# Entry into an attention loop: a column score and a row tile moved, unread products thinned, a sum of weights made earlier

## The edit

In the stretch ahead of the loop the fourth column score comes after row tile n = 21, no longer right behind the third, and the stretch ends with row tile 22; row tile 23 is made inside the first step of the first unit, behind its first column score, and the order of that step's products changes. The unread products go from 29 to 27 and are spread otherwise (one in some tiles, three in the last). The sums of absolute output weights move from tiles 16 to 19 to tiles 10 to 13. On Pool, `next_q` is cut into `marked_q` and `rounded_q`; for the first of them the next values' copy and the additions of output weights come between the two. In all later units Pool's order is as before.

```diff
--- before.py
+++ after.py
@@ -595,7 +595,7 @@
                 pool.tensor_scalar(YP[:, 0], y, 0.0, 1e6, ALU.max, ALU.min).then_inc(sem("guard_step"), 1)
                 pool.tensor_scalar(YN[:], y, 0.0, -1e6, ALU.min, ALU.max).then_inc(sem("guard_step"), 1)
 
-            def next_q(i):
+            def marked_q(i):
 
                 pool.tensor_copy(YC[:], YQ[:, i]).then_inc(sem("yc_done"), 1)
                 pool.wait_ge(sem("yc_done"), i * 2 - 1)
@@ -604,6 +604,9 @@
                 pool.tensor_scalar(FIN[:], YC[:], 0.0, 0.0, ALU.mult, ALU.add).then_inc(sem("guard_step"), 1)
                 pool.wait_ge(sem("guard_step"), i * 3)
                 pool.tensor_tensor(YP[:, 0], YP[:, 0], YN[:], ALU.add).then_inc(sem("guarded"), 1)
+
+            def rounded_q(i):
+
                 pool.wait_ge(sem("qs_loaded"), i * (2 * QS_SEM))
                 pool.wait_ge(sem("finite_done"), i * 2 + len(EARLY))
                 pool.sem_inc(sem("qp_free"), 1)
@@ -615,17 +618,20 @@
             pool.sem_inc(sem("norm_done"), 2)
             group_v(0, 0, 0, True)
             pool.wait_ge(sem("ys_done"), len(PROJ))
-            next_q(1)
+            marked_q(1)
             group_v(1, 1, 1, True)
             pool.wait_ge(sem("abso_done"), 1)
             for n, (a, b) in enumerate(((0, 1), (2, 3), (0, 2))):
                 if n == 2:
                     pool.wait_ge(sem("abso_done"), 3)
                 pool.tensor_tensor(RAWO[:, a], RAWO[:, a], RAWO[:, b], ALU.add).then_inc(sem("abso_done"), 1)
+            rounded_q(1)
             scaled_output()
+
             def two_units(i):
                 group_v(i * 2, (i & 3) * 2, 0, False)
-                next_q(i + 1)
+                marked_q(i + 1)
+                rounded_q(i + 1)
                 group_v(i * 2 + 1, (i & 3) * 2 + 1, 1, False)
                 halves_pair(i - 1, i & 1)
 
@@ -1773,6 +1779,19 @@
                     if s == CHAIN and left == 2 * MAXT:
                         maxima(U + 1, 1 - par)
                     blocks = 1 if first or left < 2 * MAXT else 2
+                    if first and s == 0:
+                        cols(0)
+                        for c in range(CH):
+                            score_rows(MAXT + AHEAD - 1, 1, 1, AHEAD - 1, c, False)
+                        cols(1)
+                        cols(2)
+                        rows(0, 0)
+                        rows(0, 1)
+                        cols(3)
+                        weigh(U, par, s, first, blocks, 0)
+                        rows(1, 0)
+                        rows(1, 1)
+                        continue
                     cols(0)
                     rows(0, 0)
                     rows(0, 1)
@@ -1788,14 +1807,17 @@
                     weigh(U, par, s, first, blocks, blocks - 1)
                     between(U, s)
 
+            SUMS = 10
             pe.wait_ge(sem("qs_loaded"), QS_SEM)
             pe.wait_ge(sem("kf_loaded"), KS_SEM)
-            for n in range(MAXT + AHEAD):
+            for n in range(MAXT + AHEAD - 1):
                 if n == MAXT + AHEAD - 3:
                     pe.wait_ge(sem("mt_done"), 1)
                     pe.wait_ge(sem("ks_ones"), 16 * LANES * 3)
-                    for j in range(REP):
+                    for j in range(REP - 1):
                         score_cols(0, 0, j)
+                if n == MAXT + AHEAD - 2:
+                    score_cols(0, 0, REP - 1)
                 if n == MAXT:
                     pe.wait_ge(sem("qs_loaded"), QS_SEM * 2)
                     pe.wait_ge(sem("kn_loaded"), KS_SEM)
@@ -1806,12 +1828,12 @@
                 if n < KT:
                     project(len(PROJ) - 1, (n,))
                 elif n < MAXT + AHEAD - 3:
-                    busy(2 if n < MAXT else 1)
+                    busy(3 if n == MAXT + AHEAD - 4 else 2 if n % 2 == 0 and not SUMS <= n < SUMS + KT or n > MAXT else 1)
                 if n == MAXT + 1:
                     pe.wait_ge(sem("ys_done"), len(PROJ))
                     maxima(0, 0)
-                if MAXT <= n < MAXT + KT:
-                    k = n - MAXT
+                if SUMS <= n < SUMS + KT:
+                    k = n - SUMS
                     pe.wait_ge(sem("abso_done"), 4)
                     ins = pe.matmul(PS[:, 6, P * k:P * k + P], ONES[:], RAWO[:, 0, P * k:P * k + P], start=True, stop=True)
                     if k == KT - 1:
```

## The computation

```python
def bitnet_linear(x, weight, scale_param):
    s = jnp.maximum(jnp.mean(jnp.abs(weight), axis=1), 1e-08)
    y = jnp.einsum('bsi,oi->bso', x, jnp.sign(weight / s[:, None]))
    y = y * (s * scale_param)[None, None, :]
    return jnp.nan_to_num(y, nan=0.0, posinf=1000000.0, neginf=-1000000.0)
q, k, v = (bitnet_linear(hidden, w, sc) for w, sc in ...)   # 32 query heads, 8 key heads of 16
scores = jnp.einsum('bhqd,bhkd->bhqk', q, k) / np.sqrt(16)
out = jnp.einsum('bhqk,bhkd->bhqd', jax.nn.softmax(scores, axis=-1), v)
return bitnet_linear(out, o_weight, o_scale)
```

## Baseline

| | us |
|---|---|
| runs, median of 3 (lowest, highest) | 704.18 (703.11, 707.70) |
| profiled execution, its own time | 703.36 |
| its span in the trace | 701.6 |
| TensorE matmul busy | 662.1 (94%) |
| VectorE busy | 576.5 (82%) |
| ScalarE busy | 392.6 (56%) |
| Pool busy | 210.7 (30%) |
| all 256 row maxima, VectorE | 305.3 (1220 ns each) |
| mean granted TensorE clock | 0.98 |

### Its profile

How to read it: one execution, slowest core, us unless ns; L and a number is a source line. 1 busy time by engine, 2 the same in 40 slices (tenths; PEclk the granted TensorE clock), 3 DMA queues, 4 the chain that set the end, 5 groups by cost and what they waited for, 6 DMA issues and landing times.

```text
span 701.6 us, 12083 instructions
## 1 busy us (share of the span) xinstructions
PE 662.1 (94%) x4441; PEld 386.4 (55%) x4441; DVE 576.5 (82%) x775; ACT 392.6 (56%) x729; POOL 210.7 (30%) x212
## 2 busy tenths in 40 slices
PE   2896999999999999999999999999999999997986
PEld 1685888787888886443333333333333333444764
DVE  6899777616876788969999999999999999682885
ACT  2342332202332133248888888888888888766442
POOL 2534233102320122511204141140414112063596
PEclk9999999999999999969999999999999999999988
DMA  8811633302200034411122121201112110000011
GB/s 294 185 31 54 168 106 113 87 1 75 76 1 0 1 100 121 99 46 47 43 62 55 32 49 32 50 18 40 30 33 48 32 45 6 10 25 9 1 46 75
DMA packets 24366, 41.13 MB, mean 59 GB/s; under 512 B 8160, under 2 KB 9504, under 8 KB 23800
## 3 DMA queue, kind: packets, MB, share of 16 engines
q1 hardware_dynamic: 24312, 40.40, 21.4%
HBM read 25.42 MB, written 2.22 MB: 39 GB/s over the span
## 4 chain that ended last, share of the span: by engine, by line
PE 72%; DVE 14%; issue 6%; ACT 4%; POOL 3%; DMA 1%; POOLq 0%; DVEq 0%; ACTq 0%
PE PS L1601 22%; PE PS L1616 20%; PE PS L1445 5%; PE PS L1447 5%; PE PS L1446 5%; PE PS L1582 4%; PE PS L1552 3%; DVE sb_XN L1031 2%; ACT sb_PR L910 2%; PE PS L1629 2%; PE PS L1570 1%; DVE sb_N L1076 1%; DVE sb_HF L1129 1%; DVE sb_UU L1123 1%; ACT sb_HH L785 1%
## 5 line engine op out<-in xcount | busy, mean ns | idle before, releaser
L1209 DVE TENSOR_REDUCE sb_MX<-PS 128x1 f32<-128x1024 f32 x256 | 305.3, 1220 | 18.7 <-PE PS L1582 14.9
L910 ACT ACTIVATE sb_PR<-PS 128x512 f32<-128x512 f32 x512 | 275.6, 600 | 56.3 <-PE PS L1601 37.3
L1582 PE MATMUL PS<-sb_KS,sb_QS 48*128 48x512 f32 x448 | 167.3, 448 | 0.0
L1616 PE MATMUL PS<-sb_PR,sb_VS 128*32 128x256 f32 (+1 forms) x1856 | 160.2, 417 | 0.1
L1601 PE MATMUL PS<-sb_QS,sb_KS 50*128 50x512 f32 x448 | 156.8, 444 | 1.1 <-ACT sb_PR L910 0.7
L1601 PEld LDWEIGHTS PS<-sb_QS,sb_KS 50*128 50x128 f32 x448 | 65.7, 184 | 89.0 <-ACT sb_PR L910 67.8
L1616 PEld LDWEIGHTS PS<-sb_PR,sb_VS 128*32 128x32 f32 x1856 | 36.6, 108 | 78.5 <-issue 51.6
L1445 PE MATMUL PS<-sb_XNH,sb_WH 128*128 128x512 f32 x176 | 69.5, 395 | 2.5 <-DVE sb_XNL L1041 1.6
L1582 PEld LDWEIGHTS PS<-sb_KS,sb_QS 48*128 48x128 f32 x448 | 67.5, 184 | 3.2 <-DVE sb_MX L1209 3.0
L1446 PE MATMUL PS<-sb_XNL,sb_WH 128*128 128x512 f32 x176 | 69.2, 393 | 0.0
L1447 PE MATMUL PS<-sb_XNH,sb_WL 128*128 128x512 f32 x176 | 69.1, 392 | 0.0
(11 more groups left out here) (199 smaller groups left out, 999.9 us busy)
## 6 DMA issues: line engine op xcount, KB each, us to landing
sb_QS<-sb_QP SPq DMA_DIRECT2D x96, 64.0 KB, 2.3
sb_P<-in_p SPq DMA_DIRECT2D x22, 256.0 KB, 2.8
sb_S<-in_s SPq DMA_DIRECT2D x22, 256.0 KB, 4.0
sb_KS<-sb_KP SPq DMA_DIRECT2D x48, 64.0 KB, 2.5
sb_S<-in_s SPq DMA_DIRECT2D x44, 64.0 KB, 2.4
sb_X<-in_x SPq DMA_DIRECT2D x4, 512.0 KB, 8.9
out<-sb_ZO SPq DMA_DIRECT2D x8, 256.0 KB, 2.0
sb_NUM<-sb_OT SPq DMA_DIRECT2D x60, 32.0 KB
```

Source lines behind the costliest of these rows:

```text
L910: act.activation(PR[:, s % 2, j], PS[:, key_bank(key_turn(U, s, j))], ACT.Exp, scale=float(HD) ** -0.5).then_inc(sem("exp_done"), 1)
L1209: dve.tensor_reduce(MX[:, par, i % LANES, i // LANES:i // LANES + 1], PS[:, b:b + 2], mybir.AxisListType.XY, ALU.max).then_inc(sem("max_do ...
L1582: ins = pe.matmul(PS[:, b + c], QS[at:at + SROWS, slot, j, P * qt:P * qt + P], keys(n // MAXT if isinstance(n, int) else None, g)[at:at + ...
L1616: ins = pe.matmul(PS[at:at + 32, 6, qs], VS[:, par, s], PR[:, s % 2, j, qs], start=(s == 0 and b == 0), stop=(s == TT - 1 and b == blocks ...
```

## Timing with the edit

The kernel now needs 1.8% more time.

The changed kernel takes 717.06 us (median of 4 runs, 714.87 to 719.27) against 703.64 us for the kernel before beside it (702.85 to 707.70): a ratio of 1.0181, 95% interval 1.0139 to 1.0223, some 13 us slower. The profiled execution took 719.27 us, with a span of 717.5 us. A ratio in this document is estimated from all executions of the two kernels except those that lie over 1.5% above the fastest of their kernel, so it can differ a little from the quotient of the two medians, which leave none out.

What follows compares the result with a forecast made beforehand. TensorE and VectorE were taken to share the pace ahead of the loop; 4.6 + 0.6 - 1.7 us, less what the entry keeps of its fall, gave about 2 to 3 us gained: 701.8 us expected, from 698.5 to 706.0.

Steps and rivals of the forecast that it cites:

- The sum: Whole kernel: 4.6 + 0.6 - 1.7 us, minus what the entry keeps of its fall, about 2 to 3 us gained.
- thinning: Row tiles ahead of the loop: fewer unread products bring tiles from 1.3 to 1.24 us, less than 1 us over some 15.
- The wait for Pool: Row tile 10: TensorE stands about 2.4 us for Pool's earlier sums of weights, of which 1.7 us reach VectorE.
- the way to the other side: Tile 10: the 2.4 us stand lowers the clock, costing more than the entry gives; about 707 us; over 1% slower: 0.07.
- The price of the fall: After the stand in tile 10: some six tiles take 2.4 instead of 1.3 us at the lowered clock, about 707 us.
- The entry: Into the first unit: reordering removes the fourth score's 0.45 us wait; about 4.6 us gained if the clock stays up.

## Looking back

### Why the prediction was wrong

**The main cause.** TensorE's granted clock fell to 0.50 at about 288 us, while TensorE stood 2.26 us for Pool's sums in row tile 10, ahead of the attention loop. From the end of that wait it stayed low for 43.0 us, into the fourth step of the first unit; in the kernel before it was low for 13.6 us. At 0.50 a row tile took 2.30 us instead of 1.31. With the 2.6 us of the wait itself that made the first column score 12.4 us later, of the 15.9 us by which the profiled span grew (the medians lie 13.4 us apart). Two parts of the change bring the clock down, each by itself on the kernel before: with the thinner unread products alone the ratio was 1.0139 (medians 714.51 and 706.52 us), with the earlier sums and Pool's new order alone 1.0145 (716.27 and 704.32 us). They do not add up to more than the 1.8% of the whole change, since the first fall already costs all the tiles up to the unit. With the wait for Pool filled and two unread products in each tile, and all else as changed, the kernel took 707.71 against 706.52 us, ratio 1.0021, and in its profile the clock stayed at 1.00 up to the entry. How the loss of the changed kernel divides between the two parts is open: with the wait filled and the unread products left thin, five executions took 702.57 to 703.44 us and five 708.37 to 718.14.

**The step that failed.** The sum took the tiles ahead of the loop to run at full clock whatever was done there: thinning entered it as 0.6 us gained, the wait as 1.7 us lost. Each alone cost some 10 us (1.4% of 704 us), as it lowers the clock.

**Unread products priced as time saved.** The prediction counted the unread products as work that could be thinned, at under 1 us of gain. They hold the clock up. With the thin pattern alone, no wait was longer than 0.31 us, and still the pair of row-tile products went from 0.73 to 1.21 us at 290.85 us. The rows that the prediction read showed only what an unread product costs at full clock, not what its absence does to the clock; that in the same profile the clock had fallen at the entry, where TensorE had stood still for no more than 0.45 us, was the hint. The Trainium skill, page "TensorE: Matmul & The Clock Gate", section "A second HAM failure mode: psum-queue depth-cycling", tells of a kernel that cycled through PSUM banks and whose TensorE paused so briefly and so often between groups of matmuls that the clock went up and down. By that, thin tiles over alternating banks would fall too, and the trace agrees as to the fall: 0.31 us was the longest wait, and the clock went to 0.50. It does not agree as to the going up and down: the clock stayed at 0.50 for 35.2 us.

**The wait for Pool: right in size, wrong in weight.** Forecast were 2.4 us of standing in tile 10 and 1.7 us at VectorE; measured were 2.26 and 1.74 us. That it would lower the clock was named as the way to the other side, but as the less likely one. With the early sums alone TensorE stood 1.33 us there, the clock fell in that wait, and all four executions took 712.58 us or more.

**The price of the fall: the mis-sized term.** For that way 707 us were given, by some six tiles at 2.4 instead of 1.3 us. The tile at the low clock was right (2.30 us), the number of tiles was not: nothing in the stretch brought the clock back, so all tiles from 11 to 22, the entry, three steps of the unit and most of a fourth ran at 0.50. The Trainium skill, page "TensorE: Matmul & The Clock Gate", section "What's actually happening", says that the default is the slow clock and activity releases it. The traces agree as far as they go: in the slowest execution with the wait filled, 13 unread products in a row brought the clock back (a pair at 1.22 us ahead of them, 0.73 us behind), and the paced tiles did not.

**The entry: the mechanism held, the gain did not.** Forecast was that the fourth score would no longer wait and that about 4.6 us would come of it if the clock stayed up. The new entry alone took 704.64 against 704.32 us, ratio 0.9994. In its profile the fourth score did not wait, the clock lasted through the column scores and fell at 304.8 us, for 17.0 instead of 13.6 us: it fell in the first step, where TensorE waited 0.29 and 0.15 us for VectorE's maxima; that these waits brought it down is likely, not shown. Its executions spread from 700.39 to 709.62 us. The mean granted clock of the fastest was 0.987, that of the profiled one 0.975; over spans of 698.6 and 704.7 us that is, by estimate, some 17 us less at the low clock, as much as the fall at the entry took. So the clock may have held there in the fastest, though no trace of it shows that.

**Left open.** 1.8 us of the changed kernel's longer span arose in the output stage, where the granted clock was 0.83 against 1.00 over 30 us. No run was made for it, but the profiles at hand part cleanly: in the four kernels with the early sums the granted clock over those 30 us was 0.77 to 0.89 (the whole change 0.83, the early sums alone 0.89, the wait filled 0.77, filled and dense 0.83), in the four with the sums in tiles 16 to 19 it was 1.00. So this part seems to go with the early sums. By what path they reach a stage that lies some 360 us later is open, and each kernel has one profile.

### What to carry to other kernels

Products that nobody reads may be the cheapest thing on the critical path: before thinning them, find a place in the trace where TensorE ran with a few more pauses and look at its granted clock there. Price a fall of the clock not by the wait that set it off, but by all the work up to the next dense stretch that can undo it; here, with the early sums alone, a wait of 1.33 us cost about 10. And when two parts of a change are each enough for a loss, undoing one need not show anything: do each alone on the kernel before, and undo both.

### What the runs showed of the hardware beyond that

The granted clock can fall with no wait worth the name: 0.31 us in the thin tiles, and in one execution in tile 6, behind no wait that the trace shows and a single tile with one product less. Executions of one kernel differ in this, and the time with it: with the wait filled and the tiles thin, the five fastest of ten took 702.57 to 703.44 us at a mean granted clock of 0.984 to 0.988, the slowest 718.14 us at 0.957.

Pool's additions slowed VectorE beside them. The replacement of 256 columns by a mask took 0.44 us with Pool idle and 1.38 us when it began 0.2 us after the start of a Pool addition of 1.27 us. The Trainium skill, page "SBUF — State Buffer", section "🔬 SBUF: two separate sides", says that VectorE, when it reads two operands from SBUF, and GpSimd take a shared pair of ports for whole instructions, whichever starts first. These lengths agree, as the replacement ended 0.3 us after that addition. Moving Pool's work earlier thus also put 0.9 us into VectorE's chain, ahead of the maximum of tile 9. In the changed kernel the wait of tile 10 hid it; with the sums put back to tiles 16 to 19, TensorE stood 0.94 us for VectorE in tile 11.
